# Feed-forward of a two-layer cross-attention model: the second batch's down products moved one block later, gate and up weights stored and split by column tile

## The chip, the cores and the metric

The kernel runs on one core of a Trainium2 chip. The metric is the device time of one execution in microseconds; less is better. The runs shown are three executions of the kernel before.

## The reference, cut to what matters

Four batches of 512 rows with 512 features pass through a cross-attention, a ternary-weight layer, a 16-head cross-attention and a gated feed-forward, each on a layer-normalized input and with a residual. The change touches only the last one:

```python
def _L1_ffn_ref(x, w_gate, w_up, w_down):
    h = silu(x @ w_gate) * (x @ w_up)      # x: (4, 512, 512), weights 512 x 2048
    h_sparse = _sparsify_2to4(h)           # of each 4 neighbouring columns the 2 largest in magnitude stay
    return h_sparse @ w_down               # 2048 x 512
x = x + _L1_ffn_ref(_layernorm(x), w_gate, w_up, w_down)
```

## The kernel before, in words

Two batches (b = 0, 1) are worked on at a time; a loop over two pairs covers the four batches. All products are 32-bit inputs split in two halves: the high half is a rounded copy (ACT writes it), the low half is source minus high half (POOL or DVE), and each product is three matmuls (high x high, high x low, low x high). Each engine walks the same list of steps and does its part of each, so the list is the queue of every engine at once; counting semaphores tie them.

The feed-forward cuts the 2048 hidden columns in four blocks ("chunks") of 512, here numbered 0 to 3. A block's hidden columns are taken with stride 4, so that tile r (0 to 3) holds column r of each group of four, and the 2:4 choice compares four tiles elementwise. The steps of a block:

- `("WP", p)`: piece p of the block's weights. SP loads it into one of three staging slots of `raw` (L455), ACT writes the high half (L822), POOL the low half (L526). Pieces 0 to 3 are two row tiles each of gate or up, 128x1024; pieces 4 and 5 are two of the four row tiles of down.
- `("GU", b, r)`: 12 gate and 12 up matmuls of 512 columns (L565), then ACT's silu (L826), DVE's product into `h_f` (L979), and ACT's magnitude (L777) one step later. The first one of a block and batch waits for piece 3. There are two bank pairs, so step r+2 needs the product of step r.
- `("CMP", b, k)` and `("KEEP", b)`: DVE's comparisons (L1001 and following); `KEEP` writes the kept values back into `h_f` (L1029).
- `("HALVES", b)`: ACT (L835) and POOL (L531) turn the four tiles of `h_f` into the operand `h_t`. `h_f` is one buffer for both batches: the product of the next `GU` into tile r waits for POOL's half of it.
- `("DN", b, i)`: 12 down matmuls (L729) in one of four banks, and DVE's addition to `x` (L971). The first one of a batch takes the four tiles of `h_t` as POOL delivers them.

The list of a middle block is, before:

```python
GU(0,0..2) CMP(0,1) GU(0,3) CMP(0,2) KEEP(0)
GU(1,0) HALVES(0) GU(1,1) GU(1,2) CMP(1,1) GU(1,3) WP0' CMP(1,2) KEEP(1)
HALVES(1) WP1' WP2' DN(0,0..3) WP3' DN(1,0..3) WP4' WP5'
```

A prime marks the next block's pieces. Block 0's pieces and its `GU(0, r)` stand in `last_group_order`, written out by hand among the last steps of the attention: `wp[3]` just ahead of the normalization `("LN", 0)`, `wp[4]` just behind `("LN", 1)`, `wp[5]` at the end. A normalization is DVE's L907, four of 128x512, behind POOL's reciprocal root (L504); PE's transposes of its output (L583) wait for all four. Block 3 has no primed pieces.

Of the kernel before, what the change touches and what calls it, by code (L numbers as in the profile page):

```python
# [59 lines left out]
def tiles(op, *ix, n=NT):  # L60
    return [(op, *ix, i) for i in range(n)]
# [73 lines left out]


def mlp_order(first, last):


    o = []  # L140
    wp = [[]] * 6 if last else [[("WP", p)] for p in range(6)]
    for b in (0, 1):
        gu = [("GU", b, r) for r in range(NR)]
        if b or not first:
            o += [gu[0], *([("HALVES", 0)] if b else []), gu[1], gu[2], ("CMP", b, 1), gu[3], *(wp[0] if b else []),
                  ("CMP", b, 2), ("KEEP", b)]
    dn = [[("DN", b, i) for i in range(NT)] for b in (0, 1)]
    o += [("HALVES", 1), *wp[1], *wp[2], *dn[0], *wp[3], *dn[1], *wp[4], *wp[5]]
    return o

# [17 lines left out]
def moves(e):  # L168
    if e[0] == "PV":
        return {"o": 1, "hi": 1} if e[3] == NT - 1 else {}  # L170
    if e[0] == "WO":
        return {"hi": 1, "w": 1, "wol": 16 * (e[1] == 0)}
    if e[0] == "LN_STATS":
        return {"step": 1} if e[2] < NT - 1 else {"step": 1, "stat": 1, "rstd": 2}
    if e[0] == "CMP":
        return {"step": (1, 3)[e[2] - 1]}
    if e[0] == "WP":
        return {"fw": 1, "hi": 1, f"piece{e[1] % 3}": 16}
    return MOVES[e[0]]


# [48 lines left out]


def build(nc, x_in, ctx_in, mask_in, wq0_in, bq0_in, wk0_in, bk0_in, w0_in, b0_in,
          wq_in, wk_in, wv_in, wo_in, wg_in, wu_in, wd_in, out):
# [8 lines left out]
    wg_cols = wg_in.rearrange("(k p) n -> p k n", p=P)  # L242
    wu_cols = wu_in.rearrange("(k p) n -> p k n", p=P)
    wd_rows = wd_in.rearrange("(c j r) n -> c j r n", c=CHUNKS, r=NR)

    with ExitStack() as es:
# [60 lines left out]
        wg, at = half_views(0, KD, CHUNK)  # L307
        wu, at = half_views(at, KD, CHUNK)
        wd, at = half_views(at, NR, D)
        h_t, at = half_views(at, 2, NR, S)  # L310
        assert at <= AREA
# [62 lines left out]
        def weight_halves(e):  # L374

            op = e[0]
            if op == "WK":
                return wk, raw_k
            if op == "WV":
                return wv, raw_v  # L380
            if op == "WQ":
                k = slice(2 * e[1], 2 * e[1] + 2)
                return part(wq, k), raw_q[:, k]
            if op == "WO":
                return part(wo, e[1]), raw_o[:, e[1]]
            piece, src = e[1], raw[:, e[1] % 3, :]
# [18 lines left out]
        def _(sp):  # L405
# [7 lines left out]
            with sp.Fori(0, PAIRS) as pair:  # L413
# [34 lines left out]
                def load_piece(piece, c):
                    dst = raw[:, piece % 3, :].rearrange("p (k n) -> p k n", k=2)
                    if piece < 4:  # L450
                        src = (wg_cols, wu_cols)[piece % 2][:, 2 * (piece // 2):2 * (piece // 2) + 2,
                                                            bass.ds(c * CHUNK, CHUNK)]
                    else:
                        src = wd_rows[bass.ds(c, 1)][0][:, 2 * (piece - 4):2 * (piece - 4) + 2, :]
                    sp.dma_start(dst, src).then_inc(mlp_landed[piece % 3], 16)  # L455

                sp.wait_ge(w_split, w_base + PER_PAIR["w"] + 1)
                stand(sp)
                for piece in range(3):
                    load_piece(piece, 0)  # L460
                for piece in range(3, 6):
                    sp.wait_ge(mlp_w_split, fw_base + (piece - 1))
                    stand(sp)
                    load_piece(piece, 0)
                with sp.Fori(1, CHUNKS) as c:
                    split = sp.snap(c * 6 + fw_base)
                    for piece in range(6):
                        sp.wait_ge(mlp_w_split, split + (piece - 1))
                        stand(sp)
                        load_piece(piece, c)  # L470
# [70 lines left out]
        def _(pe):  # L541
# [4 lines left out]
            made = {}  # L546
# [39 lines left out]
            def steps(order, pair):  # L586
                for e in order:
# [118 lines left out]
                        made["piece", e[1]] = at["fw"] + 1  # L706
                    elif op == "GU":
                        b, r = e[1:]
                        if r == 0:
                            pe.wait_ge(mlp_w_split, cnt.value("fw", made["piece", 3] + 1))  # L710
                            ready("t", made["xt", b])
                        claim("gu", at["gu"])
                        cols = slice(r * P, (r + 1) * P)
                        products(gate_ps[at["gu"] % 2][:, :], [(part(wg, k, cols), part(xt_b[b], k)) for k in range(KD)])
                        products(up_ps[at["gu"] % 2][:, :], [(part(wu, k, cols), part(xt_b[b], k)) for k in range(KD)])\
# [35 lines left out]
        def _(act):  # L751
# [27 lines left out]
            def steps(order, pair):  # L779
                for e in order:  # L780
# [27 lines left out]
                    elif op in WEIGHTS:  # L808
# [4 lines left out]
                        elif op == "WO" and e[1] == 0:  # L813
                            act.wait_ge(wo_landed, cnt.value("wol", at["wol"] + 16))
                            act.wait_ge(full["y"], cnt.value("y", cnt.n.get("y", 0)))
                        elif op == "WP":
                            slot = f"piece{e[1] % 3}"
                            act.wait_ge(mlp_landed[e[1] % 3], cnt.value(slot, at[slot] + 16))
# [238 lines left out]
```

## Time and profile before

| what | value |
|---|---|
| median of the 3 runs | 1741.98 us (1737.53 to 1742.84) |
| profiled execution, span from first to last instruction | 1738.5 us |
| profiled execution, its own time | not given apart from the span |
| mean granted TensorE clock | 0.983 |
| PE busy | 1648.3 us, 95% |
| DVE / ACT / POOL busy | 59% / 44% / 35% |
| feed-forward of pair 0 / pair 1, from GU(1,0) of block 0 to the last down product | 609.8 to 870.6 / 1474.0 to 1734.3 us |

PE is the matmul array, PEld its weight loads, DVE VectorE, ACT ScalarE, POOL GpSimd, SP the queue that issues most DMAs. A bracket at the end of a line of a timeline gives the idle time of the engine just before it and what released it. A merged line can cover more than one short wait. A busy PE may run at either of two clocks, so a line's length has to be compared with its count.

### The profile page before, as it was taken

The numbers are of one execution on the slowest core, as the hardware profiler recorded it, in microseconds if no ns is written. First come the engines' busy times: TensorE is split into PE (matmuls) and PEld (weight loads), VectorE is DVE, ScalarE is ACT, GpSimd is POOL, SyncE is SP. The second block draws the span as 40 slices with busy tenths as digits, with TensorE's granted clock in tenths as the row PEclk, the third lists the DMA queues.
The fourth block names the chain that finished last, engine by engine and source line by source line (L and its number), as shares of the span: only waits on it lengthen the run. The fifth ranks groups of instructions, "written<-read, shape, count | busy, mean of one in ns | idle before, by whom it ended". The sixth has DMA issues, their size and how long they took to land.

```text
span 1738.5 us, 25493 instructions
## 1 busy us (share of the span) xinstructions
PE 1648.3 (95%) x7784; PEld 1338.1 (77%) x7784; DVE 1029.7 (59%) x2174; ACT 767.5 (44%) x1443; POOL 608.8 (35%) x546
## 2 busy tenths in 40 slices
PE   5999999999999799999979999999999988999998
PEld 4777888888888678787757788888888867787776
DVE  6876666666657563443578766666666575534534
ACT  4335555555556242323242455555555562423332
POOL 1423323332334244524324233323332251535243
PEclk9999999999999999999989999999999999999999
DMA  4000100000001101101120000000000020112001
GB/s 143 1 19 31 31 0 30 31 30 0 30 12 51 48 25 61 62 11 37 62 95 1 19 31 31 21 9 31 30 22 8 12 74 24 37 49 73 12 25 49
DMA packets 39247, 59.43 MB, mean 34 GB/s; under 512 B 2432, under 2 KB 19584, under 8 KB 39168
## 3 DMA queue, kind: packets, MB, share of 16 engines
q1 hardware_dynamic: 38096, 55.32, 9.9%
q0 software_dynamic: 544, 2.10, 0.4%
q10 hardware_dynamic: 528, 1.05, 0.2%
q8 instruction: 38, 0.62, 0.2%
q14 instruction: 41, 0.34, 0.1%
HBM read 54.26 MB, written 4.19 MB: 34 GB/s over the span
## 4 chain that ended last, share of the span: by engine, by line
PE 56%; issue 25%; POOL 11%; DVE 5%; ACT 2%; DMA 0%; POOLq 0%; DVEq 0%; ACTq 0%
PE bank L565 38%; PE bank L693 10%; PE bank L583 8%; POOL area L526 5%; POOL area L531 4%; PE bank L729 1%; DVE xn L907 1%; DVE area L854 1%; ACT area L786 1%; DVE prob L955 1%; POOL x L515 1%; ACT area L822 1%; DMA prob<-in_ctx 0%; DVE bn L894 0%; DVE x L971 0%
## 5 line engine op out<-in xcount | busy, mean ns | idle before, releaser
L565 PE MATMUL bank<-xt,area 128*128 128x512 f32 x2304 | 541.2, 391 | 9.6 <-DVE xt L854 5.0
L565 PE MATMUL bank<-area 128*128 128x512 f32 x1968 | 537.8, 408 | 6.5 <-DVE area L938 2.4
L565 PEld LDWEIGHTS bank<-xt,area 128*128 128x128 f32 x2304 | 433.1, 189 | 103.7 <-DVE prob L979 7.6
L565 PEld LDWEIGHTS bank<-area 128*128 128x128 f32 x1968 | 349.4, 190 | 69.7 <-issue 7.3
L854 DVE TENSOR_TENSOR area<-bank,area 128x512 fp32r<-128x512 f32 x416 | 282.5, 688 | 182.9 <-ACT area L786 177.1
L521 POOL TENSOR_SCALAR prob<-prob,srec,any_valid 128x512 f32<-128x512 f32 x272 | 208.6, 772 | 516.7 <-DVE srec L961 515.4
L526 POOL TENSOR_TENSOR area<-raw,area 128x512 fp32r<-128x512 f32 (+2 forms) x144 | 236.1, 1660 | 221.4 <-ACT area L822 221.4
L770 ACT ACTIVATE prob<-prob,smin 128x512 f32<-128x512 f32 x272 | 196.7, 723 | 209.5 <-DVE smin L955 209.5
L786 ACT ACTIVATE area<-bank 128x512 fp32r<-128x512 f32 x320 | 186.7, 588 | 112.4 <-PE bank L583 112.4
L693 PE MATMUL bank<-area 128*128 128x512 f32 x768 | 219.5, 395 | 3.3 <-DVE area L854 3.0
L729 PE MATMUL bank<-area 128*128 128x512 f32 x768 | 190.5, 407 | 18.4 <-DVE x L971 10.5
L971 DVE TENSOR_TENSOR x<-bank,x 128x512 f32<-128x512 f32 x224 | 151.2, 686 | 90.4 <-PE bank L729 79.2
L729 PEld LDWEIGHTS bank<-area 128*128 128x128 f32 x768 | 147.6, 196 | 60.0 <-POOL area L531 30.3
L583 PE MATMUL bank<-ident,prob 128*128 128x128 f32 x1152 | 174.5, 276 | 15.4 <-DVE area L854 5.3
L955 DVE CUSTOM_DVE_ANT_0 prob<-bank,mask_add 128x512 f32<-128x512 f32 x272 | 183.8, 678 | 5.6 <-PE bank L565 5.1
L583 PEld LDWEIGHTS bank<-ident,prob 128*128 128x128 f32 x1152 | 143.0, 142 | 56.6 <-DVE area L854 9.6
L979 DVE TENSOR_TENSOR prob<-bank,xn 128x512 f32<-128x512 f32 x64 | 44.2, 691 | 234.1 <-ACT xn L826 220.9
L531 POOL TENSOR_TENSOR area<-prob,area 128x512 fp32r<-128x512 f32 x64 | 110.8, 1761 | 205.7 <-ACT area L835 205.7
L693 PEld LDWEIGHTS bank<-area 128*128 128x128 f32 x768 | 141.9, 188 | 40.6 <-DVE area L854 10.6
L822 ACT ACTIVATE area<-raw 128x512 fp32r<-128x512 f32 (+2 forms) x144 | 131.1, 948 | 62.4 <-PE bank L729 47.4
L826 ACT ACTIVATE xn<-bank 128x512 f32<-128x512 f32 x64 | 38.3, 598 | 258.7 <-PE bank L565 258.7
L945 DVE SCALAR_TENSOR_TENSOR area<-bank,area 128x512 fp32r<-128x512 f32 x64 | 44.2, 691 | 139.0 <-ACT area L799 139.0
(73 smaller groups left out, 1063.9 us busy)
## 6 DMA issues: line engine op xcount, KB each, us to landing
raw<-in_L_xattn_Wq SPq DMA_DIRECT2D x16, 512.0 KB, 3.6
raw<-in_L_xattn_Wo SPq DMA_DIRECT2D x16, 512.0 KB, 3.5
raw<-in_L_ffn_w_gate SPq DMA_DIRECT2D x16, 512.0 KB, 3.8
raw<-in_L_ffn_w_up SPq DMA_DIRECT2D x16, 512.0 KB, 3.8
raw<-in_L_ffn_w_down SPq DMA_DIRECT2D x16, 512.0 KB, 3.7
x<-in_x SPq DMA_DIRECT2D x4, 1024.0 KB, 8.6
out<-x SPq DMA_DIRECT2D x8, 512.0 KB, 3.0
prob<-in_ctx POOLq DMA_DIRECT2D x2, 1024.0 KB, 7.0
```

The costliest lines, as they stand in the source:

```text
L521: pool.tensor_scalar(prob[:, u, i, :], prob[:, u, i, :], srec[:, u, i:i + 1], any_valid[:, b:b + 1], ALU.mult, ALU.mult).then_inc(norm_don ...
L526: pool.tensor_tensor(dst[1], src, dst[0].bitcast(F32), ALU.subtract)\
L531: pool.tensor_tensor(h_t[1][:, e[1], r], h_f[:, r, :], h_t[0][:, e[1], r].bitcast(F32), ALU.subtract).then_inc(h_split, 1)
L565: last = nc.tensor.matmul(dst, w, m, start=i == 0, stop=i == len(ops) - 1)
L583: last = nc.tensor.transpose(tr_ps[n % 2][:, i * P:(i + 1) * P], src(i), ident[:, :])
L693: last = nc.tensor.matmul(o_ps[:, :], w, m, start=(j, k) == (0, 0), stop=(j, k) == (NT - 1, 2))
L729: last = nc.tensor.matmul(bank[RINGS["yf"][at["yf"] % 4]][:, :], w, v, start=(k, m) == (0, 0), stop=(k, m) == (NR - 1, 2))
L770: nc.scalar.activation(prob[:, u, i, :], prob[:, u, i, :], ACT.Exp, bias=smin[:, u, i:i + 1], scale=-1.0, accum_out=ssum[:, u, i:i + 1]).t ...
L786: nc.scalar.activation(dst[0], src, ACT.Copy).then_inc(hi_done, 1)
L854: V.tensor_tensor(dst[1], src, dst[0].bitcast(F32), ALU.subtract).then_inc(bump, amount)
L955: V.tensor_tensor_reduce(out=prob[:, u, i, :], in0=score_ps[at["s"] % 2][:, :], in1=mask_add[:, b, :], scale=1.0, scalar=MIN_START, op0=AL ...
L971: V.tensor_tensor(x[:, b, i, :], bank[RINGS[ring][n % SLOTS[ring]]][:, :], x[:, b, i, :], ALU.add)\
```

## The change

The list of a middle block becomes:

```python
GU(0,0..2) CMP(0,1) GU(0,3) CMP(0,2) KEEP(0) HALVES(0) DN(1,0..3) of the block before
GU(1,0) WP4 WP0' GU(1,1) WP5 WP1' GU(1,2) CMP(1,1) WP2' GU(1,3) CMP(1,2) KEEP(1) WP3'
HALVES(1) DN(0,0..3)
```

The last block ends with DN(0,..) and DN(1,..). Pieces 4 and 5, down, now belong to the block under way, not to the next, since DN(1,..) of the block before still reads the old down weights. Gate and up are rearranged on the host into one array, in which piece r is column tile r of gate and of up together, 4 KB in a row per partition; `GU(0, r)` waits for piece r alone. The staging slots are given with each piece. In block 0, `wp[4]` and `wp[5]` leave `last_group_order`, and `HALVES(0)` stands at its end.

```diff
-    wp, gu = tiles("WP", n=6), tiles("GU", 0)
+    wp, gu = [("WP", r, r % 3) for r in range(NR)], tiles("GU", 0)
...
-        y[1][2], st[1][2], gu[1], y[1][3], st[1][3], ("LN", 1), wp[4], gu[2], ("CMP", 0, 1), xt[1][0],
-        xt[1][1], gu[3], xt[1][2], xt[1][3], ("CMP", 0, 2), ("KEEP", 0), wp[5],
+        y[1][2], st[1][2], gu[1], y[1][3], st[1][3], ("LN", 1), gu[2], ("CMP", 0, 1), xt[1][0],
+        xt[1][1], gu[3], xt[1][2], xt[1][3], ("CMP", 0, 2), ("KEEP", 0), ("HALVES", 0),
...
+    down = [("WP", 4, 1), ("WP", 5, 0)]
+    ahead = [[]] * NR if last else [[("WP", r, (2, 1, 2, 0)[r])] for r in range(NR)]
+    if last:
+        down = [("WP", 4, 1), ("WP", 5, 2)]
     o = []
...
+    if not first:
+        o += [gu[0][0], gu[0][1], gu[0][2], ("CMP", 0, 1), gu[0][3], ("CMP", 0, 2), ("KEEP", 0), ("HALVES", 0), *dn[1]]
+    o += [gu[1][0], down[0], *ahead[0], gu[1][1], down[1], *ahead[1], gu[1][2], ("CMP", 1, 1), *ahead[2], gu[1][3],
+          ("CMP", 1, 2), ("KEEP", 1), *ahead[3], ("HALVES", 1), *dn[0]]
+    return o + (dn[1] if last else [])
...
-            if piece < 4:
-                k = 2 * (piece // 2)
-                dst = [h.rearrange("p k (r j) -> p k r j", r=NR) for h in part((wg, wu)[piece % 2], slice(k, k + 2))]
-                return dst, src.rearrange("p (k j r) -> p k r j", k=2, r=NR)
+            if piece < NR:
+                return (part(wgu, slice(None), slice(piece * P, (piece + 1) * P)),
+                        src.rearrange("p (m j) -> p m j", m=2 * KD))
...
+                sp.wait_ge(mlp_w_split, fw_base + 2)
+                stand(sp)
+                load_piece(3, 0, 0)
+                with sp.Fori(0, CHUNKS - 1) as c:
+                    split = sp.snap(c * 6 + fw_base)
+                    for k, (piece, ahead) in enumerate(((4, 0), (0, 1), (5, 0), (1, 1), (2, 1), (3, 1))):
+                        sp.wait_ge(mlp_w_split, split + (k + 3))
+                        stand(sp)
+                        load_piece(piece, c + ahead if ahead else c, (k + 1) % 3)
...
+                        if b == 0:
+                            pe.wait_ge(mlp_w_split, cnt.value("fw", made["piece", r] + 1))
                         if r == 0:
-                            pe.wait_ge(mlp_w_split, cnt.value("fw", made["piece", 3] + 1))
                             ready("t", made["xt", b])
...
                     elif op == "HALVES":
+                        if cnt.n.get("yf"):
+                            act.wait_ge(full["yf"], cnt.value("yf", cnt.n["yf"]))
```

The host side:

```diff
+    gu = np.stack([np.asarray(inputs["L1_ffn_w_gate"]), np.asarray(inputs["L1_ffn_w_up"])])
+    gu = gu.reshape(2, KD, P, CHUNKS, P, NR).transpose(3, 5, 2, 0, 1, 4).reshape(CHUNKS, NR, P, 2 * KD * P)
```

## Rows read from the trace of the kernel before

**Rows 1.** The page: busy time by engine, and the chain that ended last, by engine.

```profile
PE 1648.3 (95%) x7784; PEld 1338.1 (77%) x7784; DVE 1029.7 (59%) x2174; ACT 767.5 (44%) x1443; POOL 608.8 (35%) x546
...
PE 56%; issue 25%; POOL 11%; DVE 5%; ACT 2%; DMA 0%; POOLq 0%; DVEq 0%; ACTq 0%
```

**Rows 2.** Timeline of PE, second pair, third block: start us, length us, instructions [idle before].

```profile
1594.60 32.80 PE L565 MATMUL bank<-xt,area 128*128 128x512 f32 x144
1628.03 11.22 PE L565 MATMUL bank<-xt,area 128*128 128x512 f32 x48 [0.62 <-DVE prob L979]
1639.08 11.04 PE L729 MATMUL bank<-area 128*128 128x512 f32 x48
1652.74 0.97 PE L729 MATMUL bank<-area 128*128 128x512 f32 x3 [2.62 <-DVE x L971]
...
1666.00 32.80 PE L565 MATMUL bank<-xt,area 128*128 128x512 f32 x144
```

**Rows 3.** Windows: stretch, length, busy time of each engine, granted clock, DMA.

```profile
1583.00:1584.00 1.00, 1.00 (x3) 0.61 (x3) 0.00 (x0) 1.00 (x1) 1.00 (x2) 0.50 0.00 0
...
1587.00:1588.00 1.00, 1.00 (x6) 0.81 (x5) 0.30 (x1) 0.00 (x0) 1.00 (x1) 1.00 0.00 0
```

**Rows 4.** Timelines of ACT, POOL and DVE in the same block.

```profile
1640.30 2.07 ACT L822 ACTIVATE area<-raw 128x1024 fp32r<-128x1024 f32 x1
...
1666.26 2.01 ACT L822 ACTIVATE area<-raw 128x1024 fp32r<-128x1024 f32 x2 [8.07 <-PE bank L729]
...
1649.48 6.95 POOL L531 TENSOR_TENSOR area<-prob,area 128x512 fp32r<-128x512 f32 x4 [4.09 <-ACT area L835]
1656.39 8.74 POOL L526 TENSOR_TENSOR area<-raw,area 128x1024 fp32r<-128x1024 f32 x3
1667.40 4.76 POOL L526 TENSOR_TENSOR area<-raw,area 128x1024 fp32r<-128x1024 f32 x2 [2.27 <-ACT area L822]
...
1619.80 1.75 DVE L1001 TENSOR_TENSOR xn<-prob 128x1536 bf16<-128x1536 f32 x1
...
1642.92 4.08 DVE L1001 TENSOR_TENSOR xn<-prob 128x1536 bf16<-128x1536 f32 x1 [0.32 <-ACT prob L777]
...
1651.46 2.48 DVE L971 TENSOR_TENSOR x<-bank,x 128x512 f32<-128x512 f32 x4
```

**Rows 5.** Timeline of PE: the ends of the feed-forward stretch, both pairs.

```profile
633.23 11.04 PE L729 MATMUL bank<-area 128*128 128x512 f32 x48
...
846.80 11.97 PE L729 MATMUL bank<-area 128*128 128x512 f32 x51
...
1474.04 11.16 PE L565 MATMUL bank<-xt,area 128*128 128x512 f32 x48 [2.22 <-DVE xt L854]
...
1710.48 11.97 PE L729 MATMUL bank<-area 128*128 128x512 f32 x51
```

**Rows 6.** Normalization ahead of the feed-forward: timelines of PE, POOL, DVE; then L907 alone.

```profile
1433.93 1.97 PE L583 MATMUL bank<-ident,xn 128*128 128x128 f32 x8 [5.79 <-DVE xn L907]
...
1462.78 1.76 PE L583 MATMUL bank<-ident,xn 128*128 128x128 f32 x8 [1.97 <-DVE xn L907]
...
1426.81 5.87 POOL L526 TENSOR_TENSOR area<-raw,area 128x1024 fp32r<-128x1024 f32 x2
...
1458.61 2.39 POOL L526 TENSOR_TENSOR area<-raw,area 128x1024 fp32r<-128x1024 f32 x1
1458.67 3.98 DVE L907 TENSOR_SCALAR xn<-x,mv,rstd 128x512 f32<-128x512 f32 x4 [1.56 <-POOL rstd L504]
...
1427.03 6.84 DVE L907 TENSOR_SCALAR xn<-x,mv,rstd 128x512 f32<-128x512 f32 x4
...
L907 DVE TENSOR_SCALAR xn<-x,mv,rstd x64: 527/541/3070, 28.4 to 1462.1; 128x512 f32<-128x512 f32 x64
```

**Rows 7.** First block: POOL's low parts of h; the loading of a piece (KB, landing).

```profile
1482.06 6.96 POOL L531 TENSOR_TENSOR area<-prob,area 128x512 fp32r<-128x512 f32 x4 [4.76 <-ACT area L835]
...
raw<-in_L_ffn_w_gate SPq DMA_DIRECT2D x16, 512.0 KB, 3.8
```

More of the change, by code:

```diff
@@ L131, in last_group_order @@
         v[1][1][3], xt[0][0], xt[0][1], y[1][0], xt[0][2], xt[0][3], y[1][1], st[1][0], gu[0], st[1][1],
-        y[1][2], st[1][2], gu[1], y[1][3], st[1][3], ("LN", 1), wp[4], gu[2], ("CMP", 0, 1), xt[1][0],
-        xt[1][1], gu[3], xt[1][2], xt[1][3], ("CMP", 0, 2), ("KEEP", 0), wp[5],
+        y[1][2], st[1][2], gu[1], y[1][3], st[1][3], ("LN", 1), gu[2], ("CMP", 0, 1), xt[1][0],
+        xt[1][1], gu[3], xt[1][2], xt[1][3], ("CMP", 0, 2), ("KEEP", 0), ("HALVES", 0),
     ]
 def mlp_order(first, last):
-    o = []
[L141 to L149, printed above, removed]
+    gu = [[("GU", b, r) for r in range(NR)] for b in (0, 1)]
+    dn = [[("DN", b, i) for i in range(NT)] for b in (0, 1)]
+    down = [("WP", 4, 1), ("WP", 5, 0)]
+    ahead = [[]] * NR if last else [[("WP", r, (2, 1, 2, 0)[r])] for r in range(NR)]
+    if last:
+        down = [("WP", 4, 1), ("WP", 5, 2)]
+    o = []
+    if not first:
[3 more added lines that the diff above has]
+    return o + (dn[1] if last else [])
 MOVES = {
@@ L177, in moves @@
     if e[0] == "WP":
-        return {"fw": 1, "hi": 1, f"piece{e[1] % 3}": 16}
+        return {"fw": 1, "hi": 1, f"piece{e[2]}": 16}
     return MOVES[e[0]]
@@ L232, in build @@
 def build(nc, x_in, ctx_in, mask_in, wq0_in, bq0_in, wk0_in, bk0_in, w0_in, b0_in,
-          wq_in, wk_in, wv_in, wo_in, wg_in, wu_in, wd_in, out):
+          wq_in, wk_in, wv_in, wo_in, wgu_in, wd_in, out):
     x_rows = x_in.rearrange("(q b) (i p) d -> q p b i d", b=2, p=P)
@@ L241, in build @@
     wo_rows = wo_in.rearrange("(g h d) n -> g d h n", g=GROUPS, h=HPG)
-    wg_cols = wg_in.rearrange("(k p) n -> p k n", p=P)
-    wu_cols = wu_in.rearrange("(k p) n -> p k n", p=P)
     wd_rows = wd_in.rearrange("(c j r) n -> c j r n", c=CHUNKS, r=NR)
@@ L306, in build @@
         att_t = [half_views(att_at, NT, S)[0], half_views(2 * 2 * KC * S, NT, S)[0]]
-        wg, at = half_views(0, KD, CHUNK)
-        wu, at = half_views(at, KD, CHUNK)
+        wgu, at = half_views(0, 2 * KD, CHUNK)
         wd, at = half_views(at, NR, D)
@@ L385, in weight_halves @@
                 return part(wo, e[1]), raw_o[:, e[1]]
-            piece, src = e[1], raw[:, e[1] % 3, :]
-            if piece < 4:
-                k = 2 * (piece // 2)
-                dst = [h.rearrange("p k (r j) -> p k r j", r=NR) for h in part((wg, wu)[piece % 2], slice(k, k + 2))]
-                return dst, src.rearrange("p (k j r) -> p k r j", k=2, r=NR)
+            piece, src = e[1], raw[:, e[2], :]
+            if piece < NR:
+                return (part(wgu, slice(None), slice(piece * P, (piece + 1) * P)),
+                        src.rearrange("p (m j) -> p m j", m=2 * KD))
             k = 2 * (piece - 4)
@@ L446, in _, with load_piece @@
                     load_wo(g)
[L448 to L452, printed above, removed]
+                def load_piece(piece, c, slot):
+                    if piece < NR:
+                        dst, src = raw[:, slot, :], wgu_in[bass.ds(c, 1)][0][piece]
                     else:
+                        dst = raw[:, slot, :].rearrange("p (k n) -> p k n", k=2)
                         src = wd_rows[bass.ds(c, 1)][0][:, 2 * (piece - 4):2 * (piece - 4) + 2, :]
-                    sp.dma_start(dst, src).then_inc(mlp_landed[piece % 3], 16)
+                    sp.dma_start(dst, src).then_inc(mlp_landed[slot], 16)
                 sp.wait_ge(w_split, w_base + PER_PAIR["w"] + 1)
@@ L459, in _ @@
                 for piece in range(3):
-                    load_piece(piece, 0)
-                for piece in range(3, 6):
-                    sp.wait_ge(mlp_w_split, fw_base + (piece - 1))
-                    stand(sp)
[L464 to L470, printed above, removed]
+                    load_piece(piece, 0, piece)
+                sp.wait_ge(mlp_w_split, fw_base + 2)
[7 more added lines that the diff above has]
+                        load_piece(piece, c + ahead if ahead else c, (k + 1) % 3)
+                for k, piece in enumerate((4, 5)):
+                    sp.wait_ge(mlp_w_split, fw_base + 6 * (CHUNKS - 1) + (k + 3))
+                    stand(sp)
+                    load_piece(piece, CHUNKS - 1, (k + 1) % 3)
                 sums = sp.snap(pair * PER_PAIR["yf"] + (PER_PAIR["yf"] + SLOTS["yf"]))
@@ L713, in steps @@
                         cols = slice(r * P, (r + 1) * P)
-                        products(gate_ps[at["gu"] % 2][:, :], [(part(wg, k, cols), part(xt_b[b], k)) for k in range(KD)])
-                        products(up_ps[at["gu"] % 2][:, :], [(part(wu, k, cols), part(xt_b[b], k)) for k in range(KD)])\
+                        products(gate_ps[at["gu"] % 2][:, :], [(part(wgu, k, cols), part(xt_b[b], k)) for k in range(KD)])
+                        products(up_ps[at["gu"] % 2][:, :], [(part(wgu, KD + k, cols), part(xt_b[b], k)) for k in range(KD)])\
                             .then_inc(full["gu"], 1)
@@ L816, in steps @@
                         elif op == "WP":
-                            slot = f"piece{e[1] % 3}"
-                            act.wait_ge(mlp_landed[e[1] % 3], cnt.value(slot, at[slot] + 16))
+                            slot = f"piece{e[2]}"
+                            act.wait_ge(mlp_landed[e[2]], cnt.value(slot, at[slot] + 16))
                             if e[1] == 4 and cnt.n.get("yf"):
@@ L1035 @@
 _INS = ["x", "ctx_1024", "mask_BxS2_bf1", "L0_xattn_Wq", "L0_xattn_bq", "L0_xattn_Wk", "L0_xattn_bk", "L0_ffn_weight",
-        "L0_ffn_bias", "L1_xattn_Wq", "L1_xattn_Wk", "L1_xattn_Wv", "L1_xattn_Wo", "L1_ffn_w_gate", "L1_ffn_w_up",
-        "L1_ffn_w_down"]
+        "L0_ffn_bias", "L1_xattn_Wq", "L1_xattn_Wk", "L1_xattn_Wv", "L1_xattn_Wo", "L1_ffn_w_gate_up", "L1_ffn_w_down"]
 def kernel(**inputs):
@@ L1046 @@
     arrays, args = {}, []
+    gu = np.stack([np.asarray(inputs["L1_ffn_w_gate"]), np.asarray(inputs["L1_ffn_w_up"])])
+    gu = gu.reshape(2, KD, P, CHUNKS, P, NR).transpose(3, 5, 2, 0, 1, 4).reshape(CHUNKS, NR, P, 2 * KD * P)
+    laid = {**inputs, "L1_ffn_w_gate_up": gu}
     for name in _INS:
-        a = np.ascontiguousarray(inputs[name])
+        a = np.ascontiguousarray(laid[name])
         if a.dtype == np.bool_:
```

## The prediction, as put on record

> **What bounds the kernel now.** I read the page first: PE is busy 95% of the span, POOL, ACT and DVE between 35% and 59%, and the chain that ended last is PE for 56%, with POOL as the largest other engine [rows 1]. So only time in which PE is late or slow can be won, and in the whole span that is less than 6%. I then read the timeline of PE through the feed-forward, since the share of busy time hides a slow clock. One middle block runs from 1594.60 to 1666.00, 71.40 us for 288 matmuls of 512 columns [rows 2]. Undisturbed, 144 gate and up matmuls take 1628.03 - 0.62 - 1594.60 = 32.81 us, 0.228 each, and 48 down ones about 11.04, 0.230 each [rows 2]. The block at this pace would be 192 x 0.2278 + 96 x 0.230 = 65.8 us. It loses 5.6 us, at two places: 0.6 ahead of GU(1,2), and the rest between the first and the last down product: 13.66 us from DN(0) to DN(1), and 13.26 for DN(1), where 11 each would do.
>
> The windows say why DN(1) itself is slow. It stands for 2.6 us, and in the same place of the block before the granted clock then reads 0.50, that is 1.2 GHz, with three matmuls in a microsecond; four microseconds later it reads 1.00, with six [rows 3]. One wait thus costs twice.
>
> The timelines of the others show what is late. DN(1) needs HALVES(1) and the banks that DVE's additions for DN(0) free, and both stand behind KEEP(1). With ACT held 2.07 us by piece 0, and DVE's widest comparison at 4.08 us where it takes 1.75 beside an idle POOL, POOL begins the low parts of h at 1649.48 and DVE the additions at 1651.46, 10.4 and 12.4 us after the last GU ended at 1639.08 [rows 2, 4]. DN(0) covers only 11.
>
> **The change, part by part.**
>
> *Down products one block later.* DN(1) of the block before now stands behind GU(0,3), 33 us after GU(1,3), when its operand (17 us after it, 1656.4 in these rows) and its banks are long there [rows 4]. HALVES(1) now has DN(0) and GU(0,0), GU(0,1) ahead of the first place that can stop PE: GU(0,2) needs the product of GU(0,0), and this needs POOL's half of the tile it overwrites. POOL has the first tile of HALVES(1) about 10.4 + 1.7 = 12.1 us after GU(1,3) [rows 2, 4]; GU(0,2) comes at 11 + 2 x 5.5 = 22. That leaves some 9 us. HALVES(0) likewise starts right at KEEP(0) instead of behind the silu of GU(1,0), and DN(1) adds 11 us of cover: the 0.6 at GU(1,2) goes. All losses of a middle block should go.
>
> I sum over the whole stretch. In pair 1, from 1474.04 to 1710.48, PE does 672 gate and up matmuls and 288 down: 672 x 0.2278 + 288 x 0.230 = 219.3 against 236.4, so 17.1. In pair 0, where I begin at 633.23, behind a slow stretch whose cause stays, to 846.80: 576 x 0.2278 + 288 x 0.230 = 197.5 against 213.6, so 16.1 [rows 5]. Together **33.2 us**. The last block's two down groups follow each other as before and keep their small waits.
>
> *Cost of the moved pieces.* Pieces 4 and 5 now must be split between GU(1,0) and DN(0). In a middle block ACT has 16 us for it and POOL's queue holds the two down pieces and one or two gate and up ones, 2.4 us each [rows 4]; POOL's total of 30 us (two times 6.95, 8.74, 4.76 and about 2.9 for piece 0) lies in a block of 66. Nothing is on the path there. In block 0 it is tight: POOL's low parts of HALVES(0) start at 1482.06 and take 6.96 [rows 7], then pieces 4, 0', 5 at 2.4 each end near 1496.2, and DN(0) is due at 1474.04 + 22 = 1496.0 [rows 5]. Piece 1' can be loaded only when piece 4 has left its slot, and lands 3.8 us later [rows 7]: ACT waits for it ahead of the silu of GU(1,2), up to 4 us, which only delays KEEP(1), where 9 us are to spare. Below, this costs nothing (an idle POOL may start HALVES(0) a microsecond sooner); above, 3 us each pair, if all three pieces take the 2.9 us of the strided ones. I take **0.5 each, 1.0**. PE gets three more semaphore waits a block, all long fulfilled; waits of that kind ahead of each GU leave no gap in the 144 matmuls in 32.8 [rows 2]: nothing.
>
> *The new layout.* ACT read gate and up with a stride of four elements, 2.0 us a piece; a down piece, read in order, takes 2.01 for two, 1.0 each. POOL's go from 8.74 / 3 = 2.9 to 4.76 / 2 = 2.4 [rows 4]. The new pieces are read in order and written in runs of 128; nearest are the down pieces, and I take their times. In the middle blocks this pays nothing, since nothing there is late any more. It pays at the first normalization: L907, four times 0.54 us alone, took 6.84 beside two of POOL's pieces of 5.87, and PE stood 5.79 for it [rows 6]. POOL done 1.1 sooner gives 1.1 each pair, **2.2**; at the least 0.
>
> The Trainium skill (SBUF — State Buffer, Who interferes with whom) states that VectorE and GpSimd take a shared port pair as an exclusive lock, for a whole instruction, and lists the scalar-operand form that L907 uses and two-input elementwise ones. By it the wait ends with POOL's work, and the gain is the full 1.1; were it shared bandwidth, L907 would slow in proportion and the gain be smaller. The rule speaks against the change at KEEP(1), now beside up to two splits: the comparison could be late by both, 4.8 us, which still lies in the 9 us.
>
> *Piece 4 out of the last normalization.* L907 behind LN(1) took 3.98 us beside the 2.39 of piece 4 and PE stood 1.97 [rows 6]. Without it 4 x 0.54 = 2.2, so 1.8 sooner each pair, **3.6**; at the least 0, if the silu work around it takes its place. ACT's relief in the last attention steps (4 us less in pieces 0 to 3) may give up to 0.7 each pair; I take nothing.
>
> **Sum:** 33.2 + 2.2 + 3.6 - 1.0 = 38.0 us of the profiled 1738.5. That execution's own time isn't shown apart from its span; the three runs lie at 1737.53 to 1742.84, so little lies around it, and the median is 3.5 above. 1738.5 - 38.0 = 1700.5; against the median, 1741.98 - 38.0 = **1704.0**.
>
> **The rivals.**
>
> *Only the moved products pay.* The normalizations stay as slow, because L907 meets POOL however short its pieces are, or something else is due at the same moment. For it: four L907 stretched to nearly all of POOL's two pieces. Against it: piece 4 is gone altogether. 1741.98 - 33.2 + 1 = 1710.
>
> *Block 0 takes some back.* The queue of HALVES(0), three splits and two landings is 2 to 3 us late in each pair, and the stop brings the half clock with it, as in rows 3, for 1.5 to 2 more: 4 to 5 each, 1712 to 1714.
>
> *A new wait in each block.* KEEP(1), delayed by the splits beside it, or the pieces, cost half of what was won: 1741.98 - 19 = 1723. Against it stand 9 us at the one place and 6 at the other.
>
> *Slower.* Piece 5 arrives so late that DN(0) waits in every block. It must come more than 6 us later than I work out before PE stops at all, and slower than now needs a stop of over 5 us more in six middle places, 12 us late in all, or 3 and more splits beyond those there are: 1750. POOL's 30 of 66 us speak against it.
>
> *The clock gives more.* A stop of 2.6 us was followed by some three at half clock [rows 2, 3], so 1.5 lost. If the 1.97 us stop behind LN(1) had the same sequel, it goes too: 1 to 1.5 us each pair, and with ACT's relief up to 2.2 each: 1702 down to 1699, and to 1697 if block 0 costs nothing.
>
> **How the numbers follow.** Forecast 0.60 (its own range 1699 to 1708), only the moved products 0.14, block 0 takes back 0.09, a wait in each block 0.06, more 0.06, slower 0.03, no effect at all 0.02. A range to 1714 holds the first, second, third and nearly all of "more" down to 1697; out of it stay about 0.15. About 0.3%, 5 us, is what a measurement here can tell from no change: faster by more 0.95, within 0.02, slower 0.03.
>
> **What would show it.** A middle block of 65.6 to 66.5 us between one GU(0,0) and the next, 288 matmuls without a wait, and the clock at 1.00 throughout; no wait of L729 except in the last block; HALVES(0) done before the silu of GU(1,0); gate and up pieces at 1.0 on ACT and 2.4 on POOL; the wait for L907 behind LN(0) near 4.7 and that behind LN(1) under 0.5. I am wrong if a wait of L729 on POOL's L526 or on a piece appears, or if the new pieces, written in runs, are no faster.

## The result, and the profile after

The changed kernel takes 1694.57 us (median of 4 runs, 1693.18 to 1695.79), beside 1739.76 us before in the same comparison; the ratio is 0.9737, 95% interval 0.9725 to 0.975. The profiled execution spans 1692.7 us instead of 1738.5, 45.8 less, where 38.0 was forecast; 1694.57 lies below the low end of 1697. The direction and the place were right, the size was not. Of the 9.4 us between 1704.0 and 1694.57, 2.2 come from the starting value: the forecast was taken off a median of 1741.98, and the kernel before measured 1739.76 in this comparison. From that value the forecast would have been 1701.8 and the low end 1694.8, still above the result.

The page of the kernel after (busy time, chain, and the group of the down matmuls) against [rows 1]:

```profile
PE 1630.7 (96%) x7784; PEld 1334.9 (79%) x7784; DVE 1020.5 (60%) x2174; ACT 734.9 (43%) x1443; POOL 593.9 (35%) x546
...
PE 58%; issue 23%; POOL 11%; DVE 5%; ACT 2%; DMA 0%; POOLq 0%; DVEq 0%; ACTq 0%
...
L731 PE MATMUL bank<-area 128*128 128x512 f32 x768 | 178.6, 390 | 1.5 <-POOL area L532 1.5
```

The same group on the page of the kernel before:

```profile
L729 PE MATMUL bank<-area 128*128 128x512 f32 x768 | 190.5, 407 | 18.4 <-DVE x L971 10.5
```

The idle time is the number to read: the down matmuls (L731, before L729) stood 18.4 us before and stand 1.5 now.

The timeline of PE after, two and a half units of the new order, against [rows 2]. From the second GU group of block 1 at 1512.35 to that of block 2 at 1577.63 is one full turn, 65.28 us for 288 matmuls, where [rows 2] had 71.40 and 65.6 to 66.5 was named as the sign; no line has a wait. In the last block (1664.67) DN(1) still follows DN(0) directly, and its small waits for POOL's tiles are back as before:

```profile
1512.35 21.92 PE L566 MATMUL bank<-xt,area 128*128 128x512 f32 x96
1534.11 11.04 PE L731 MATMUL bank<-area 128*128 128x512 f32 x48
1544.99 21.92 PE L566 MATMUL bank<-xt,area 128*128 128x512 f32 x96
1566.75 11.04 PE L731 MATMUL bank<-area 128*128 128x512 f32 x48
1577.63 21.92 PE L566 MATMUL bank<-xt,area 128*128 128x512 f32 x96
...
1664.67 11.98 PE L731 MATMUL bank<-area 128*128 128x512 f32 x51
1676.88 0.97 PE L731 MATMUL bank<-area 128*128 128x512 f32 x3 [0.23 <-POOL area L532]
```

The same turn in the windows (length, busy time of PE, PEld, DVE, ACT, POOL, granted clock, DMA): PE busy throughout, clock 1.00, POOL 28.2 us of it.

```profile
1512.35:1577.63 65.28, 65.28 (x289) 54.07 (x288) 29.96 (x48) 19.98 (x30) 28.23 (x16) 1.00 0.15 48
```

POOL's timeline after shows the next block's piece 3 ahead of HALVES(1), as forecast, and HALVES(1) starting 9.9 us after GU(1,3) ended at 1534.11, against 10.4 in [rows 4]. It is hardly earlier. What has changed is that DN(0) and two GU are now between it and the first who asks:

```profile
1537.40 2.49 POOL L527 TENSOR_TENSOR area<-raw,area 128x1024 fp32r<-128x1024 f32 x1 [3.99 <-ACT area L824]
1544.04 6.92 POOL L532 TENSOR_TENSOR area<-prob,area 128x512 fp32r<-128x512 f32 x4 [4.16 <-ACT area L839]
```

Ahead of the feed-forward, PE after, against [rows 5, 6]. The wait behind LN(0) is 4.70 instead of 5.79; the transposes behind LN(1) (1437.28) have no wait instead of 1.97; the wait of 2.22 ahead of GU(1,0) stayed:

```profile
1410.61 1.97 PE L584 MATMUL bank<-ident,xn 128*128 128x128 f32 x8 [4.70 <-DVE xn L911]
...
1437.28 1.09 PE L584 MATMUL bank<-ident,xn 128*128 128x128 f32 x8
1438.13 5.72 PE L566 MATMUL bank<-xt,area 128*128 128x512 f32 x24
...
1446.94 22.05 PE L566 MATMUL bank<-xt,area 128*128 128x512 f32 x96 [2.22 <-DVE xt L858]
```

And the reason for the 4.70, in the timeline of POOL and DVE after: two pieces on POOL now 4.85 us together instead of 5.87, and L911 (before L907), 5.74 long instead of 6.84, ends 1.2 us behind them in both kernels.

```profile
1404.51 4.85 POOL L527 TENSOR_TENSOR area<-raw,area 128x1024 fp32r<-128x1024 f32 x2
1404.81 5.74 DVE L911 TENSOR_SCALAR xn<-x,mv,rstd 128x512 f32<-128x512 f32 x4
```

In block 0, ACT after: behind pieces 4, 0' and 5 it stands 5.85 us for the load of piece 1', and the silu of GU(1,2) comes at 1467.03, some 3.7 us after its products. PE did not wait for it (the 96 matmuls from 1446.94 have no wait behind their start).

```profile
1459.16 1.05 ACT L824 ACTIVATE area<-raw 128x1024 fp32r<-128x1024 f32 x1
1466.07 1.06 ACT L824 ACTIVATE area<-raw 128x1024 fp32r<-128x1024 f32 x1 [5.85 <-DMA raw<-in_L_ffn_w_gate_up]
1467.03 0.58 ACT L828 ACTIVATE xn<-bank 128x512 f32<-128x512 f32 x1
```

### The profile page after: what moved, and what is told of

Same layout as the page of the kernel before. It is cut to its first block, busy times and chain, and to the rows that moved or that the text cites. A ratio compares the mean times of both kernels' runs of the same rounds, so it can differ in the third digit from the quotient of the medians.

```text
span 1692.7 us, 25591 instructions
## 1 busy us (share of the span) xinstructions
PE 1630.7 (96%) x7784; PEld 1334.9 (79%) x7784; DVE 1020.5 (60%) x2174; ACT 734.9 (43%) x1443; POOL 593.9 (35%) x546
## 4 chain that ended last, share of the span: by engine, by line
PE 58%; issue 23%; POOL 11%; DVE 5%; ACT 2%; DMA 0%; POOLq 0%; DVEq 0%; ACTq 0%
PE bank L566 39%; PE bank L694 10%; PE bank L584 8%; POOL area L527 5%; POOL area L532 5%; PE bank L731 1%; DVE area L858 1%; ACT area L788 1%; DVE xn L911 1%; DVE prob L959 1%; POOL x L516 1%; ACT area L824 1%; POOL rstd L505 0%; DMA prob<-in_ctx 0%; DVE bn L898 0%
## 5 line engine op out<-in xcount | busy, mean ns | idle before, releaser
L566 PE MATMUL bank<-area 128*128 128x512 f32 x1968 | 539.3, 409 | 6.5 <-DVE area L942 2.4
L527 POOL TENSOR_TENSOR area<-raw,area 128x512 fp32r<-128x512 f32 (+2 forms) x144 | 221.0, 1551 | 165.7 <-ACT area L824 165.4
L788 ACT ACTIVATE area<-bank 128x512 fp32r<-128x512 f32 x320 | 186.7, 588 | 116.0 <-PE bank L584 115.9
L694 PE MATMUL bank<-area 128*128 128x512 f32 x768 | 219.3, 395 | 3.2 <-DVE area L858 3.2
L731 PE MATMUL bank<-area 128*128 128x512 f32 x768 | 178.6, 390 | 1.5 <-POOL area L532 1.5
L731 PEld LDWEIGHTS bank<-area 128*128 128x128 f32 x768 | 143.5, 188 | 34.3 <-POOL area L532 4.2
L801 ACT ACTIVATE area<-bank 128x512 fp32r<-128x512 f32 x96 | 57.1, 594 | 137.0 <-PE bank L566 136.9
```

The lines of the kernel that those rows point to most:

```text
L527: pool.tensor_tensor(dst[1], src, dst[0].bitcast(F32), ALU.subtract)\
L566: last = nc.tensor.matmul(dst, w, m, start=i == 0, stop=i == len(ops) - 1)
L694: last = nc.tensor.matmul(o_ps[:, :], w, m, start=(j, k) == (0, 0), stop=(j, k) == (NT - 1, 2))
L731: last = nc.tensor.matmul(bank[RINGS["yf"][at["yf"] % 4]][:, :], w, v, start=(k, m) == (0, 0), stop=(k, m) == (NR - 1, 2))
L788: nc.scalar.activation(dst[0], src, ACT.Copy).then_inc(hi_done, 1)
```

## The experiments

Each kernel was compared with the kernel before on its own chip; "slower than the changed kernel" is worked out from the two ratios, 0.9737 against that of the experiment, times 1740.

### The layout alone

The old order of the steps, with the pieces of gate and up laid out and split by column tile:

```diff
-            if piece < 4:
-                k = 2 * (piece // 2)
-                dst = [h.rearrange("p k (r j) -> p k r j", r=NR) for h in part((wg, wu)[piece % 2], slice(k, k + 2))]
-                return dst, src.rearrange("p (k j r) -> p k r j", k=2, r=NR)
+            if piece < NR:
+                return (part(wgu, slice(None), slice(piece * P, (piece + 1) * P)),
+                        src.rearrange("p (m j) -> p m j", m=2 * KD))
```

> The old order of the steps, with gate and up in the new layout. Theory (two causes: the down products lacked cover, and strided pieces made them later): ACT passes the next block's piece 0 in 1.0 us instead of 2.07 and POOL in 2.4 instead of 2.9, so HALVES(1) comes about 1.5 us sooner and the wait of 2.6 us ahead of DN(1) shrinks to about 1.1; with the 1.1 us at the first normalization and 0.4 at the transposes, each pair, that is 10 us less than before, and up to 20 if the half clock behind the wait goes with it: ratio 0.988 to 0.994. Rival (the order is all): 3 us less, ratio 0.998.

Measured: 1733.15 us, ratio 0.9943 (0.9927 to 0.996), at the upper end of the theory, and the rival of 0.998 is out. PE's timeline of two middle blocks:

```profile
1563.95 11.04 PE L724 MATMUL bank<-area 128*128 128x512 f32 x48
1576.95 0.96 PE L724 MATMUL bank<-area 128*128 128x512 f32 x3 [1.96 <-POOL area L526]
...
1589.67 32.80 PE L560 MATMUL bank<-xt,area 128*128 128x512 f32 x144
...
1634.13 11.04 PE L724 MATMUL bank<-area 128*128 128x512 f32 x48
1647.13 12.88 PE L724 MATMUL bank<-area 128*128 128x512 f32 x48 [1.96 <-POOL area L526]
1659.84 32.80 PE L560 MATMUL bank<-xt,area 128*128 128x512 f32 x144
```

The wait fell to 1.96, by 0.66 instead of 1.5. Most of the microsecond that ACT is ahead didn't reach the end. The timelines show POOL's piece 0 beside another comparison of DVE, and a comparison that takes 0.42 alone lasts 2.51:

```profile
1566.30 2.64 POOL L521 TENSOR_TENSOR area<-raw,area 128x1024 fp32r<-128x1024 f32 x1 [10.42 <-ACT area L817]
1566.71 2.51 DVE L1000 TENSOR_TENSOR xn<-xn 128x512 bf16<-128x512 bf16 x1
```

The windows of the first microseconds of DN(1) in the same two blocks teach more. The granted clock is 1.00 in one and 0.57 in the other:

```profile
1577.00:1581.00 4.00, 3.15 (x10) 1.70 (x11) 1.16 (x2) 2.27 (x3) 4.00 (x4) 1.00 0.00 0
1647.10:1651.10 4.00, 3.97 (x10) 2.59 (x11) 1.24 (x3) 2.35 (x3) 4.00 (x4) 0.57 0.00 0
```

Yet from DN(1)'s first matmul to the next GU(0,0) both take the same, 12.72 and 12.71 us (1576.95 to 1589.67, 1647.13 to 1659.84). So the 1.84 us beyond 10.88 are not the clock's in these two blocks. POOL's tiles of HALVES(1) come every 1.24 us and three matmuls of each need 0.68 at full speed; at the half clock they took about the time in which PE would wait anyway.

That holds while the low stretch ends with the tiles. In two other blocks of this kernel the half clock began only behind the first three matmuls and outlasted the tiles, and DN(1) took 13.05 and 13.04 (646.31 to 659.36, 1506.47 to 1519.51). In the kernel before its six lengths are 12.74 to 13.33, 2.0 us in all beyond 12.72. In the block of [rows 2], 13.26, the tiles account for 1.84 and the half clock for 0.54. My sentence that one wait costs twice, through the clock, had the sum right and most of the cause wrong.

### The strided read put back

```diff
-                        src.rearrange("p (m j) -> p m j", m=2 * KD))
+                        src.rearrange("p (a j r) -> p a r j", a=2, r=4))
```

(and the host's array stored to match.)

> The changed kernel, with the staged gate and up pieces in memory so that ACT and POOL read them with a stride of four elements again; order and all else as changed. Theory (in the middle blocks the pieces are off the path): only the first normalization (1.1 us) and the transposes ahead of it (0.4) come back, each pair, and up to 1 in block 0: 3 to 5 us slower than the changed kernel, ratio to before 0.976. Rival (shorter pieces carry the middle blocks): waits in all six middle places, 10 us and more slower, ratio 0.980 or above.

Measured: 1697.94 us, ratio 0.9746 (0.9733 to 0.9759), 1.6 us slower than the changed kernel by the ratios, whose intervals overlap, and 4.2 by the two spans (1696.9 against 1692.7). The rival of 10 us and more is out. Of the 4.2, the timelines put 2.9 at the first normalization and the transposes ahead of it (PE waits 5.80 again instead of 4.70, in both pairs), close to the 1.1 and 0.4 each of the first theory. Another 1.4 lie in the attention of the second pair, whose steps are the same in both kernels; that the spans differ by what the theory said is in part luck. The turn in the middle stays 65.28 us (1516.54 to 1581.82 in its timeline of PE). The groups of 128x1024 pieces, ACT and POOL, first strided, then in order:

```profile
L825 ACT ACTIVATE area<-raw 128x1024 fp32r<-128x1024 f32 x48 | 81.8, 1718 | 10.1 <-DMA raw<-in_L_ffn_w_gate_up 9.9
```
```profile
L528 POOL TENSOR_TENSOR area<-raw,area 128x1024 fp32r<-128x1024 f32 x48 | 136.3, 2854 | 55.3 <-ACT area L825 55.3
```

The same two groups of the changed kernel:

```profile
L824 ACT ACTIVATE area<-raw 128x1024 fp32r<-128x1024 f32 x48 | 49.9, 1053 | 13.5 <-DMA raw<-in_L_ffn_w_gate_up 13.4
```
```profile
L527 POOL TENSOR_TENSOR area<-raw,area 128x1024 fp32r<-128x1024 f32 x48 | 116.8, 2445 | 55.5 <-ACT area L824 55.2
```

32 of the 48 are gate and up: 0.665 x 48 / 32 = 1.0 us less each on ACT, 0.41 x 48 / 32 = 0.6 less on POOL. That is 51 us less work of the two engines, and in the new order almost none of it shows in the time.

### Piece 4 back behind the second normalization

```diff
-        y[1][2], st[1][2], gu[1], y[1][3], st[1][3], ("LN", 1), gu[2], ("CMP", 0, 1), xt[1][0],
+        y[1][2], st[1][2], gu[1], y[1][3], st[1][3], ("LN", 1), ("WP", 4, 1), gu[2], ("CMP", 0, 1), xt[1][0],
```

> The changed kernel with block 0's piece 4 back behind the second normalization, where it stood before. Theory (a stop of 2 us brings the half clock): the 1.97 us wait for L907 comes back and with it about 1.5 us at 1.2 GHz, each pair: 7 us slower than the changed kernel, ratio to before 0.978. Rival (the low stretches have another cause and only moved by chance): 2 x 1.97 = 4 us, ratio 0.976.

Measured: 1700.52 us, ratio 0.9766 (0.9753 to 0.978): 5.0 us slower than the changed kernel, between the two. PE's timeline in pair 0 and in pair 1:

```profile
598.20 1.09 PE L585 MATMUL bank<-ident,xn 128*128 128x128 f32 x8 [1.98 <-DVE xn L912]
599.05 5.72 PE L567 MATMUL bank<-xt,area 128*128 128x512 f32 x24
```
```profile
1439.73 1.48 PE L585 MATMUL bank<-ident,xn 128*128 128x128 f32 x8 [1.98 <-DVE xn L912]
1440.86 7.06 PE L567 MATMUL bank<-xt,area 128*128 128x512 f32 x24
```

The wait of 1.98 is back in both. In pair 0 the 24 matmuls of GU(0,3) behind it ran at full clock (5.72 long), in pair 1 partly at the low one (7.06 long). In the kernel before it was the same pair 1 that paid at this place, 24 matmuls from 1464.20 taking 6.59 us to the next line. So a stop of 2 us can bring the half clock but doesn't always, and both theories had half of it. The split is regular: in all four profiles that have this stop (before, and the first, third and fifth experiment) the half clock followed in pair 1 and not in pair 0. Why is open.

### Pieces 2 and 3 behind the first normalization

```diff
-        y[0][3], st[0][3], wp[2], v[1][1][0], t[1][1][2], v[1][1][1], t[1][1][3], v[1][1][2], wp[3], ("LN", 0),
-        v[1][1][3], xt[0][0], xt[0][1], y[1][0], xt[0][2], xt[0][3], y[1][1], st[1][0], gu[0], st[1][1],
+        y[0][3], st[0][3], v[1][1][0], t[1][1][2], v[1][1][1], t[1][1][3], v[1][1][2], ("LN", 0),
+        v[1][1][3], xt[0][0], xt[0][1], wp[2], y[1][0], xt[0][2], xt[0][3], wp[3], y[1][1], st[1][0], gu[0], st[1][1],
```

> The changed kernel with block 0's pieces 2 and 3 moved from ahead of the first normalization to behind the first transposes of its output; GU(0,2) and GU(0,3) need them only 18 us and more later. Theory (L907 is held by POOL's two splits): L907 x4 takes 2.2 us instead of about 5.7, PE's wait falls from 4.7 to near 1.2, and the half clock behind it goes too: 3.5 to 5.5 us each pair, 1683 to 1688, ratio 0.968 to 0.970. Rival (something else is due at the same time, the last P*V copies or the rstd): under 2 us in all.

Measured: 1683.23 us, ratio 0.9668 (0.9654 to 0.9681), about 12 us faster than the changed kernel, and a little beyond the 0.968 of the theory. DVE's timeline has the four L911 in 1.91 us instead of 5.74, with nothing moved but the two pieces beside them:

```profile
1398.64 1.91 DVE L911 TENSOR_SCALAR xn<-x,mv,rstd 128x512 f32<-128x512 f32 x4
```

In the changed kernel the first two of the four took 2.35 and 2.56 us, each ending 0.3 behind one of POOL's pieces (2.37 and 2.52 long), and the last two 0.54, as alone. The Trainium skill (SBUF — State Buffer, Who interferes with whom) states an exclusive lock, held for a whole instruction, and the trace agrees: with bandwidth merely shared there would be no reason for two instructions of 0.54 us to end with two pieces of 2.4 and 2.5. PE waits 0.86 instead of 4.70, and the transposes behind it take 0.85 from start to start of the next line instead of 1.62:

```profile
1400.60 1.09 PE L584 MATMUL bank<-ident,xn 128*128 128x128 f32 x8 [0.86 <-DVE xn L911]
...
1434.61 22.05 PE L566 MATMUL bank<-xt,area 128*128 128x512 f32 x96 [2.22 <-DVE xt L858]
```

The 2.22 ahead of GU(1,0) is still there. In pair 0 of this kernel the half clock followed it, 23.54 for 96 matmuls, and in pair 1, the line above, not:

```profile
600.65 23.54 PE L566 MATMUL bank<-xt,area 128*128 128x512 f32 x96 [2.22 <-DVE xt L858]
```

This move became possible by the change, since only now does GU(0, r) wait for its own piece.

### The old order, with one step moved

Old order and new layout, and the next block's piece 0 behind HALVES(1) instead of ahead of KEEP(1):

```diff
-            o += [gu[0], *([("HALVES", 0)] if b else []), gu[1], gu[2], ("CMP", b, 1), gu[3], *(wp[0] if b else []),
-                  ("CMP", b, 2), ("KEEP", b)]
+            o += [gu[0], *([("HALVES", 0)] if b else []), gu[1], gu[2], ("CMP", b, 1), gu[3],
+                  ("CMP", b, 2), ("KEEP", b)]
...
-    o += [("HALVES", 1), *wp[1],
+    o += [("HALVES", 1), *wp[0], *wp[1],
```

> The old order and the new layout, with only the next block's piece 0 moved from ahead of KEEP(1) to behind HALVES(1). Theory: the 2 us wait ahead of DN(1) goes, as in block 3 that has no such piece; left are three waits of 0.2 to 0.3 and the pace of POOL's tiles (1.8 us a block), 0.6 ahead of GU(1,2), and some 0.6 ahead of GU(0,0), since four pieces of 2.4 us now stand behind HALVES(1) on POOL: a middle block of about 68.5 us instead of 71.4, 17 to 20 us faster than before, ratio 0.988 to 0.990. Rival (only cover for DN(1) helps, whatever is ahead of KEEP(1)): as with the layout alone, 0.994.

Measured: 1725.13 us, ratio 0.9908 (0.9893 to 0.9923). That is just short of the theory's 0.988 to 0.990, and the rival, 0.994, is out. PE's timeline, one middle block of 68.90 us (1514.07 to 1582.97), 68.5 forecast:

```profile
1514.07 32.93 PE L560 MATMUL bank<-xt,area 128*128 128x512 f32 x144 [0.62 <-POOL area L521]
1547.62 11.20 PE L560 MATMUL bank<-xt,area 128*128 128x512 f32 x48 [0.62 <-DVE prob L974]
1558.66 11.91 PE L724 MATMUL bank<-area 128*128 128x512 f32 x51
1570.86 0.96 PE L724 MATMUL bank<-area 128*128 128x512 f32 x3 [0.29 <-POOL area L526]
...
1582.97 32.92 PE L560 MATMUL bank<-xt,area 128*128 128x512 f32 x144 [0.49 <-POOL area L521]
```

So of the 45 us some 8 to 10 come by the layout in the old order (by the medians and by the ratio), another 6 to 8 by moving one step of a piece, and the remaining 30 only by the new order. Of these, 5.0 belong to piece 4, which the new order takes off the second normalization (third experiment). That leaves some 25 for DN(1) taken away from HALVES(1), together with HALVES(0) moved up to KEEP(0); no run here parts these two.

### How much cover the new order has

Three, then ten, more POOL operations ahead of the low parts of HALVES(1), one after the other, into a scratch tile; in the other places where HALVES stands they are 8 columns wide:

```diff
                     elif op == "HALVES":
+                        long = e[1] == 1 and ("DN", 1, 0) not in order[order.index(e):]
+                        pool.wait_ge(hi_done, cnt.value("hi", at["hi"] + 1))
+                        for m in range(3):
+                            cols = slice(0, S if long else 8)
+                            pool.tensor_tensor(v_tmp[:, cols], h_f[:, 0, cols], h_t[0][:, e[1], 0, cols].bitcast(F32),
+                                               ALU.subtract).then_inc(pad_done, 1)
+                            pool.wait_ge(pad_done, cnt.value("pad", at["pad"] + m + 1))
```

> The changed kernel with three more POOL operations of 128x512 ahead of the low parts of HALVES(1) in all blocks but the last (they write to a scratch tile and change no result). Theory (HALVES(1) has about 9 us to spare): they put it 4 to 6 us later and cost nothing, within 2 us of the changed kernel, ratio 0.974. Rival (the new order just fits): 5 us in each of six blocks, ratio 0.990.

> As with three, but ten more POOL operations, 14 to 18 us. Theory: GU(0,2) waits for the product of GU(0,0), this for the first tile of HALVES(1), 5 to 8 us late: 30 to 50 us in six blocks, plus up to 1.5 each from the half clock, 1725 to 1750 in all, ratio 0.992 to 1.007, with waits of L566 on DVE's L983. Rival (more cover than worked out): under 10 us.

Measured: with three, 1696.66 us, ratio 0.9742 (0.9727 to 0.9757), not to be told from the changed kernel. POOL's timeline has them, 5.9 us, and PE's beside them runs on, 21.76 us for 96 matmuls from 1547.96, as without them:

```profile
1547.00 5.91 POOL L535 TENSOR_TENSOR v_tmp<-prob,area 128x512 f32<-128x512 f32 x3 [4.15 <-ACT area L847]
1552.99 5.04 POOL L540 TENSOR_TENSOR area<-prob,area 128x512 fp32r<-128x512 f32 x4
```
```profile
1547.96 21.92 PE L574 MATMUL bank<-xt,area 128*128 128x512 f32 x96
1569.72 11.04 PE L739 MATMUL bank<-area 128*128 128x512 f32 x48
```

With ten, 1757.13 us, ratio 1.009 (1.0075 to 1.0106), 61 us slower than the changed kernel and above the 1725 to 1750 expected, slower than before by 0.9%. The waits of PE name the mechanism, L574 (GU) on the product of a GU before it:

```profile
PE bank L574 <- DVE prob L991: 40.5, 7, 8.7
```

One of them in PE's timeline, 8.03 us ahead of GU(0,2), and behind it 48 matmuls that take 13.8 instead of 10.9:

```profile
1534.55 13.97 PE L574 MATMUL bank<-xt,area 128*128 128x512 f32 x48 [8.03 <-DVE prob L991]
```

Of the 40.5 us, 38.8 stand in the six blocks, within the 30 to 50 forecast; the seventh wait, 1.7, is in the first block of pair 1, where the ten operations of 8 columns took 4.65. The rest is mostly half clock. Behind each of the six stops nothing else is waited for and it is paid in full: 1.8 to 3.0 us in 48 matmuls, 14 in all, where up to 1.5 each was expected (mean clock of the run 0.974 against 0.989). In the last block of each pair the operations of 8 columns, 4.59 us, put a stop of 2.76 ahead of DN(1), which costs 2.8 us.

The cover can be read off these stops. Counted from the start of DN(0), POOL has the first tile of HALVES(1) after 13.1 us in the changed kernel, after 17.2 with three more operations and after 26.7 with ten. (The tile is less late than the operations are long: the first of HALVES(1) takes 3.16 us in the changed kernel and 1.26 to 1.29 behind them.) So 4.1 us later cost nothing, and 13.6 us later brought stops of 5.5 in four of the six blocks. The difference, 8.1 us, is what was covered, where some 9 were worked out.

### Products by row tile in the first GU

On top of the pieces behind the normalization:

```diff
+                            ready("t", made["xt", b] - 2)
...
+                        for ks in ((0, 1), (2, 3)):
+                            if r == 0 and ks[0]:
+                                ready("t", made["xt", b])
+                            for ps, first in ((gate_ps, 0), (up_ps, KD)):
```

> The changed kernel with pieces 2 and 3 behind the first normalization, and in the first GU of each batch the products of row tiles 0 and 1, gate and up, ahead of those of tiles 2 and 3, so that it need not wait for the last two transposes of its input. Theory: the 2.2 us wait ahead of GU(1,0) in block 0 is covered by 12 matmuls of 0.227, and 0.2 ahead of GU(0,0) too: 4.8 us and, where the half clock followed, 1.5 more; 1676 to 1679, ratio 0.963 to 0.965. Rival (the transposes' halves are then late for tile 2 by as much, because ACT and DVE do them one after the other): under 1 us.

Measured: 1678.49 us, ratio 0.9644 (0.9631 to 0.9657), the fastest here, 16 us faster than the changed kernel. PE's timeline in pair 1:

```profile
1429.30 11.15 PE L722 MATMUL bank<-xt,area 128*128 128x512 f32 x48
1441.78 11.18 PE L722 MATMUL bank<-xt,area 128*128 128x512 f32 x48 [1.32 <-DVE prob L989]
```

The 2.22 ahead of GU(1,0) is gone, and 1.32 has come back 12 us later, ahead of GU(1,2), for DVE's product of GU(1,0) (L989). That product begins at 1441.03, behind 1.25 us of waiting for its silu, which in ACT's queue stands behind HALVES(0): the margin there was thinner than the stop that was taken away.

## Why the prediction was wrong in size

The spans differ by 45.8 us, forecast 38.0. Read between the same two instructions of both timelines, the difference divides so:

| part | forecast | measured | where |
|---|---|---|---|
| feed-forward stretch | 33.2 | 36.4 | pair 0: 213.57 to 195.84; pair 1: 236.44 to 217.73 |
| block 0's late pieces | -1.0 | 0 | no wait of PE behind 1446.94 |
| wait behind LN(0) | 2.2 | 2.2 | 5.79 to 4.70 each pair |
| wait behind LN(1) | 3.6 | 4.1 | 1.97 shown, 2.07 by the starts, to none each pair |
| transposes of the last attention steps | 0 | 0.7 | 0.3 each pair |
| half clock at the normalizations and at GU(1,0) | 0 | 2.5 | 3.10 won; behind LN(0) 0.75 lost in pair 0, 0.12 won in pair 1 |
| elsewhere | 0 | -0.1 | small shifts in the attention |

**The pace, 3.2 us, the largest miss.** The step that failed is "I sum over the whole stretch", with 0.2278 and 0.230 us for a matmul. Both were read off lengths of merged lines: 11.04 for 48 holds the tail of the last matmul, which lies under the next line, and the 0.62 of the wait that I subtracted understates what a stop costs. From start to start of adjoining lines an undisturbed turn has 65.28 / 288 = 0.2267. In the rows of before each stretch from start to start holds a stop or begins behind one (48 matmuls in 11.05 us from 1628.03 to 1639.08), and what a stop and its restart cost beyond the wait shown I counted as pace. At 1.1 ns too much for each of 672 gate and up matmuls and 3.3 for each of 288 down ones, that is 1.7 in pair 1, and about as much in pair 0.

**The clock, 2.5 us.** It was named as a rival and given nothing in the sum. In the kernel before, the half clock followed the stop behind LN(1) in pair 1 (1.6 us) and that ahead of GU(1,0) in pair 0 (23.41 us for 96 matmuls instead of 21.91):

```profile
609.82 23.57 PE L565 MATMUL bank<-xt,area 128*128 128x512 f32 x96 [2.22 <-DVE xt L854]
```

After, neither happened. The first is the change's doing: the stop is gone, and the third experiment brings stop and low stretch back in pair 1. The second can't be put down to the change. The stop of 2.22 is still there, and the kernel with three more POOL operations, whose steps are the same up to that place, had the low stretch behind it again (23.48 us for the 96), as had the fourth experiment; so 1.5 of the 45.8 us may be chance. What decides whether a 2 us stop is followed by the half clock stays open.

**Block 0, 1.0 us, and the small rest, 1.1.** The rival that block 0 takes some back was wrong: ACT was late as worked out (3.7 us, "up to 4"), and it lay in the cover.

**What was right.** The mechanism: DN(1) waited for lack of cover, and the whole of the wait went, 5.6 forecast and 6.1 won in the block of [rows 2]. The 9 us to spare at GU(0,2) were nearly there: 8.1 by the stops at ten operations, and nothing lost with the tile 4.1 us later. In the new order the layout pays nothing in the middle blocks and 1.1 each at LN(0), and removing piece 4 takes the wait behind LN(1) away. **What was right for another reason:** DN(1)'s slow start was put down to the half clock. The first experiment shows that it was for the larger part the pace of POOL's tiles, 1.84 us of a block, with the same length at clock 1.00 and at 0.57; the half clock added 0.02 to 0.61 where it outlasted the tiles. The new order removed both, so the sum did not tell.

The range was too narrow at its low end because the misses that could only add to the gain (clock, transposes, a pace that a line's length makes too slow) were left out or judged small, and their sum was never made.

## What to carry to other kernels

Read the pace of an undisturbed stretch from start to start of two lines, never from the length of a merged one; over a thousand matmuls a nanosecond or three each is microseconds. When an engine's operand is late, count what could lie between its making and its use before making it faster: here the shorter weight pieces bought 8 to 10 us in the old order, moving one step 6 to 8 more, and the new order, with the consumer behind full groups, some 25. VectorE's normalization beside GpSimd's pieces could not end before them (5.74 us instead of 1.91); once a tile waits only for its own piece of the weights, the pieces can be moved off the normalization, which was worth another 12.

## What the runs showed of the hardware that was not expected

A half clock can cost nothing: with operands arriving every 1.24 us, DN(1) took 12.72 us at the full clock and 12.71 with a mean clock of 0.57 over its first 4 us. Where the low stretch outlasted the operands it cost up to 0.61 (kernel before).

Behind stops of 1.96 to 2.22 us the half clock came at some places and not at others (23.41 against 21.89 to 21.91 us for 96 matmuls, 6.59 against 5.56 for 24), and behind the same stop in one kernel and not in another whose steps up to there are the same. In the kernel before all six stops of 2.6 ahead of DN(1) and both of 5.8 behind LN(0) had it, and in the changed kernel both of 4.7.

And the length of a GpSimd operation sets that of a short VectorE one beside it: 0.42 became 2.51 beside a piece of 2.64, and two normalizations of 0.54 became 2.35 and 2.56 beside pieces of 2.37 and 2.52, so that all four together took 5.74 instead of 1.91.
